# Linear attention's feed-forward: the last 64 gate and 64 up features in one product

## The chip, the core and the metric

The kernel runs on one core of a Trainium2 chip. The metric is device time in microseconds, the median of repeated executions; the kernel before takes 2683.72 us (three runs, 2682.7 to 2686.49). Five engines work side by side, each through its own list of instructions in order, and meet at semaphores: TensorE (PE in the profile, with PEld for its weight loads), VectorE (DVE), ScalarE (ACT), GpSimd (POOL) and SyncE (SP), which issues the transfers.

## The reference, cut to what matters

Two layers over 8 batches of 512 tokens with 256 features. The change touches the feed-forward at the end of the second layer's attention block, the gated linear attention:

```
HIDDEN = (D * 4 * 2 // 3 + 63) // 64 * 64        # D = 256, so 704
x = x + _gla(h, wq, wk, wv, gk_w1, gk_w2, gk_b, wg, gnorm_w, wo)
h2 = rmsnorm(x, ffn_norm_w)
ffn = jax.nn.silu(h2 @ w_gate) * (h2 @ w_up) @ w_down
return x + ffn
```

The 704 hidden features are five and a half blocks of 128.

## The kernel before

The stages run one after another: modulation, attention, mixture of experts, linear attention (`gla_stage`, some 1805 to 2348 us in the profile), sparse feed-forward. Every fp32 product of these stages is done as three (`products`, lines 64 to 66): operands are split into a high and a low half, and high x high, high x low and low x high are summed in PSUM.

In `gla_stage` the eight batches go through two lanes of buffers in turn. Each engine's list is written by hand as nine steps (`steps()`). In a step three batches overlap: `now` does its attention core, `back`, one batch older, its feed-forward, and `coming`, one younger, its projections; `back` and `coming` share a lane, and so its PSUM tiles X and Y.

The feed-forward is computed with features on the partitions and the 512 tokens as columns. The 704 features are padded with zeros to 768, six blocks c = 0 to 5:

- `gate_up(c)` (PE): 12 products of 512 columns, six for the gates into bank 0 of X, six for the ups into bank 1. For c > 0 it first waits for `hidden(c-1)`, which has read X.
- `activate(c)` (ACT, line 1981): silu of bank 0 into t2.
- `hidden(c)` (DVE, line 2185): t2 times bank 1, into t1. It signals `f_done`.
- `act_high(c)` (ACT, line 1989) rounds t1 to the high half, `act_low(c)` (POOL, line 1689) subtracts for the low half.
- `down(c)` (PE, line 1842): 12 products of 256 columns, summed over c in Y.

PE does `down(c-2)` ahead of `gate_up(c)`, with parts of `now`'s attention between the first blocks. Behind `gate_up(5)` it goes on with the first half of `now`'s outputs (`outputs`, lines 1800 and 1806), the transposes of `coming`'s rows into the same X (`turn_rows`, line 1716, which waits for `hidden(5)` of `back` and for `coming`'s rows from line 2069), then `down(4)`, `down(5)` and the second half of the outputs. VectorE does the roots and the row scalings of `coming` (line 2069) between `hidden(4)` and `hidden(5)`.

`SplitWeights` loads the weights in entries, one transfer each, into lane 1's unused buffers; once, during the first step, ACT rounds each entry to its high half (line 827) and VectorE subtracts for the low half (line 835, by the helper at line 71). PE's waits on `w.ready` count these entries.

Of the kernel before, what the change touches and what calls it, by code (L numbers as in the profile page):

```python
# [5 lines left out]
ALU = mybir.AluOpType  # L6
ACT = mybir.ActivationFunctionType
# [6 lines left out]
P = 128  # L14
B, S, D = 8, 512, 256
TILES = S // P
KD = D // P
# [43 lines left out]
def products(nc, out, still, moving, start, stop, **kw):  # L61


    nc.tensor.matmul(out, still[0], moving[0], start=start, stop=False, **kw)  # L64
    nc.tensor.matmul(out, still[0], moving[1], start=False, stop=False, **kw)  # L65
    return nc.tensor.matmul(out, still[1], moving[0], start=False, stop=stop, **kw)  # L66
# [186 lines left out]
class MoeFront:  # L253
# [4 lines left out]
    experts, wide, shared = 128, 1024, 256  # L258
    piece = 512
    entries = (("router", KD * experts), ("ex_down", D), ("sh_gate", KD * shared), ("sh_up", KD * shared),  # L260
               ("ex_gate", KD * wide), ("ex_up", KD * wide), ("sh_down", 2 * D))
# [1204 lines left out]
def gla_stage(nc, io, keep, front):  # L1466
# [4 lines left out]
    heads, hk, hv, chunk, rank = 8, 16, 32, 64, 16  # L1471
    keys, vals = heads * hk, heads * hv
    chunks = S // chunk
    inner = 768
    ki = inner // P
    gate_norm = 16.0
    rms_eps = 1e-6
    with ExitStack() as ctx:
        m = Alloc(nc, ctx, "gla")
        m.sems.extend(front.m.sems)  # L1480
        entries = [("g_o", KD * D), ("g_gate", KD * inner), ("g_up", KD * inner), ("g_down", ki * D)]
        low2 = m.sb("low2", [rank, keys])
        low_bias = m.sb("low_bias", [P, 1])
        norm_cols = front.norm_cols
# [103 lines left out]
        w = SplitWeights(nc, m, io, entries, lanes[1].area[:, 8192 - sum(n for _, n in entries):], ())  # L1588
# [8 lines left out]
        def steps():  # L1597


            def batch(n):  # L1600
                return (lanes[n % 2], n // 2) if 0 <= n < B else None

            return [(batch(j), batch(j - 1), batch(j + 1), batch(j + 2)) for j in range(B + 1)]

        @block.sync
        def _(sp):
# [28 lines left out]
            for now, back, _, _ in steps():  # L1635
                if now:
                    load_residual(*now)
                if back:
                    store(*back)
                if now and now[1] + 1 < B // 2:  # L1640
                    sp.wait_ge(now[0].x1_done.sem, now[0].x1_done.done(now[1]))
                    load_input(now[0], now[1] + 1)
# [4 lines left out]
        def _(pool):  # L1647
# [43 lines left out]
            for now, back, coming, later in steps():  # L1691
                if back:
                    act_low(*back, 0)
                if coming:
                    scale_rows(*coming)
                if back:
                    act_low(*back, 1)
                if coming:
                    shift_rows(*coming)
                if back:  # L1700
                    act_low(*back, 2)
                if now:
                    scale_gate(*now)
                if back:
                    for c in range(3, ki):
                        act_low(*back, c)

        @block.tensor
        def _(pe):
# [110 lines left out]

            def gate_up(ln, i, c):
                if c == 0:
                    pe.wait_ge(w.ready, w.count("g_up"))
                else:
                    pe.wait_ge(ln.f_done.sem, ln.f_done.after(i, c))
                for g, name in enumerate(("g_gate", "g_up")):
                    for k in range(KD):
                        if c == 0 and g == 0:
                            pe.wait_ge(ln.ht_ready.sem, ln.ht_ready.after(i, KD + k + 1))
                        col = k * inner + c * P  # L1830
                        mm = products(nc, ln.X[:, g, :], w.part(name, col, col + P),
                                      (ln.hT[0][:, k, :], ln.hT[1][:, k, :]), k == 0, k == KD - 1)
                mm.then_inc(ln.gu_done.sem, 1)
# [70 lines left out]
        def _(act):  # L1904
# [73 lines left out]
            def activate(ln, i, c):  # L1978
                act.wait_ge(ln.gu_done.sem, ln.gu_done.after(i, c + 1))
                at = slice((c % 2) * 512, (c % 2 + 1) * 512)  # L1980
                nc.scalar.activation(ln.t2[:, at], ln.X[:, 0, :], ACT.Silu).then_inc(ln.sg_done.sem, 1)

            def act_high(ln, i, c):
                act.wait_ge(ln.f_done.sem, ln.f_done.after(i, c + 1))
# [57 lines left out]
        def _(dve):  # L2042
# [133 lines left out]
            def hidden(ln, i, c):  # L2176
                dve.wait_ge(ln.sg_done.sem, ln.sg_done.after(i, c + 1))
                if c >= 2:

                    dve.wait_ge(ln.fl_done.sem, ln.fl_done.after(i, c - 1))  # L2180
                elif c == 0:

                    dve.wait_ge(ln.ht_ready.sem, ln.ht_ready.done(i))
                at = slice((c % 2) * 512, (c % 2 + 1) * 512)
                nc.vector.tensor_tensor(ln.t1[:].rearrange("p t d -> p (t d)")[:, at], ln.t2[:, at], ln.X[:, 1, :], ALU.mult).then_inc(ln.f_done.sem, 1)

            def sum_up(ln, i):
                dve.wait_ge(ln.down_done.sem, ln.down_done.done(i))
# [30 lines left out]
            for now, back, coming, later in steps():  # L2219
# [5 lines left out]
                if back:  # L2225
                    hidden(*back, 0)
# [3 lines left out]
                if back:  # L2230
                    hidden(*back, 1)
                if now:
                    own_blocks(*now, 1)
                if back:
                    hidden(*back, 2)
# [426 lines left out]
def build(nc, io):  # L2662
    with ExitStack() as ctx:
        k = Alloc(nc, ctx, "keep")
        keep = {"ident": k.sb("ident", [P, P]), "causal": k.sb("causal", [P, S]),
                "mod": k.sb("mod", [P, 2, MODS * KD, B])}
        Apart.passed = k.sem("passed")

        keep["raw_loaded"] = [k.counted(f"raw_loaded{n}", 16) for n in range(4)]
        modulation_stage(nc, io, keep)  # L2670
        left, right = ExitStack(), ExitStack()
        moe_front = MoeFront(nc, Alloc(nc, left, "moef"))
        attention_stage(nc, io, keep, moe_front)
        gla_front = GlaFront(nc, io, Alloc(nc, right, "glaf", "right"))
        moe_stage(nc, io, keep, moe_front, gla_front)
        left.close()
        gla_stage(nc, io, keep, gla_front)
        right.close()
        sparse_ffn_stage(nc, io, keep)


def layout(i):

    import numpy as np
    f = {}
    f["x"] = i["L0_attn_x"].reshape(B * S, D)

    def feature_major(w):
        return w.reshape(NH, DH, KD, P).transpose(3, 0, 2, 1).reshape(P, NH, KD * DH)

    f["wqk"] = np.stack([feature_major(i["L0_attn_W_Q"]), feature_major(i["L0_attn_W_K"])], axis=2)
    f["wv"] = i["L0_attn_W_V"].reshape(PAIRS, 2, DH, KD, P).transpose(4, 0, 3, 1, 2).reshape(P, PAIRS, KD * 2 * DH)
    f["wo"] = i["L0_attn_W_O"].transpose(2, 0, 1).reshape(P, PAIRS, 2 * D)
    for l in range(2):
        f[f"c{l}"] = i[f"L{l}_c"].T.reshape(KD, P, B).transpose(1, 0, 2).reshape(P, KD * B)
        f[f"wmod{l}"] = i[f"L{l}_wmod"]

    def rows(w):
        return w.reshape(-1, P, w.shape[1]).transpose(1, 0, 2).reshape(P, -1)

    def rivals_apart(w):
        return w.reshape(*w.shape[:-1], 2, P, 4).swapaxes(-1, -2)

    sp_in = np.stack([rivals_apart(i[f"L1_ffn_w_{n}"]) for n in ("gate", "up")])
    f["sp_in"] = sp_in.reshape(2, KD, P, 8, P).transpose(2, 3, 0, 1, 4).reshape(P, 8, 2 * KD * P)
    f["sp_down"] = rivals_apart(i["L1_ffn_w_down"].T).reshape(D, 8, P).transpose(2, 1, 0)
    ex = {"router": rows(i["L0_ffn_w_router"])}
    for n in ("gate", "up", "down"):
        ex[f"ex_{n}"] = rows(i[f"L0_ffn_w_{n}"])
        ex[f"sh_{n}"] = rows(i[f"L0_ffn_shared_w_{n}"])  # L2710
    f["g_q"], f["g_k"], f["g_o"] = (rows(i[f"L1_attn_w{n}"]) for n in "qko")
    f["g_vg"] = rows(np.concatenate([i["L1_attn_wv"], i["L1_attn_wg"]], axis=1))
    wide = 768
    for n in ("gate", "up"):
        f[f"g_{n}"] = rows(np.pad(i[f"L1_attn_w_{n}"], ((0, 0), (0, wide - 704))))
    f["g_down"] = rows(np.pad(i["L1_attn_w_down"], ((0, wide - 704), (0, 0))))
    f["gk_w1"] = rows(i["L1_attn_gk_w1"]).reshape(P, KD * 16)
    f["gk_w2"] = i["L1_attn_gk_w2"]
    f["gk_b"] = i["L1_attn_gk_b"].reshape(P, 1)
    f["norm_cols"] = np.stack([i["L1_attn_norm1_w"].reshape(KD, P).T, i["L1_attn_ffn_norm_w"].reshape(KD, P).T], axis=1)  # L2720
    f["gnorm"] = i["L1_attn_gnorm_w"].reshape(1, 32)
    f["moe_w"] = np.concatenate([ex[name] for name, _ in MoeFront.entries], axis=1)
    f["amplitudes"] = i["L0_ffn_amplitudes"]
    f["expert_scale"] = i["L0_ffn_expert_scale"].reshape(P, 1)
    return {n: np.ascontiguousarray(a) for n, a in f.items()}
# [23 lines left out]
```

## Time and profile before

| | |
|---|---|
| median of three runs | 2683.72 us |
| the profiled execution | 2682.99 us, span 2681.0 us, mean granted TensorE clock 0.966 |
| busy: PE / DVE / ACT / POOL | 91% / 72% / 48% / 13% of the span |
| the linear-attention stage | some 540 us, nine steps, most of about 60 us |

The span is the time from the first to the last instruction; about 2 us of an execution lie around it. A row of the order of time gives start and duration in us; matmuls are pipelined, so that consecutive ones overlap and their spacing is shorter than their duration. The granted clock is the share of full speed that TensorE had in a stretch, 1.00 for 2.4 GHz and 0.50 for 1.2 GHz.

### The profile page before, as it was taken

The page shows a single profiled execution, that of the slowest core. Times are in us where ns is not written, and L with a number is a line of the kernel's source. Part 1 is how long each engine was busy: PE and PEld are TensorE (multiplying, and loading weights), DVE is VectorE, ACT ScalarE, POOL GpSimd, SP SyncE. Part 2 cuts the span into 40 slices and gives each one's busy share as a digit, 9 for nine tenths or more (in the row PEclk, how much of TensorE's full clock was granted, in tenths as well). Part 3 has the DMA queues.
Part 4 walks back from the last instruction along what each step waited for, and adds up shares of the span by engine and source line. Part 5 has one row for each costly group of instructions (what it writes and reads, how often), then busy time and mean ns, then how long its engine had stood idle before and what let it go on. Part 6 is the DMA issues. An engine that isn't in the chain of part 4 may idle for free. (4 is left out here: it accounts for less than half of the span.)

```text
span 2681.0 us, 46235 instructions
## 1 busy us (share of the span) xinstructions
PE 2448.0 (91%) x15736; PEld 2131.1 (79%) x15736; DVE 1928.6 (72%) x4702; ACT 1283.4 (48%) x2866; POOL 340.8 (13%) x332
## 2 busy tenths in 40 slices
PE   4999999999999999999998999976999999659997
PEld 2898988989989899899897777864767777548886
DVE  4777777777777676777776777765777776369997
ACT  1555555555555555555554333324555454145552
POOL 4700000000000000000210233221222231110000
PEclk7999999999999999999999999987999999879999
DMA  4411102111121121111311101111010000021111
GB/s 140 139 61 67 56 39 81 47 47 72 55 72 48 47 73 47 55 65 55 101 58 34 32 29 51 35 58 62 30 42 31 31 30 19 18 96 34 52 36 44
DMA packets 82813, 146.68 MB, mean 55 GB/s; under 512 B 6368, under 2 KB 59888, under 8 KB 82304
## 3 DMA queue, kind: packets, MB, share of 16 engines
q1 hardware_dynamic: 79168, 133.62, 14.0%
q0 software_dynamic: 3520, 11.54, 1.5%
q8 instruction: 61, 1.00, 0.2%
q14 instruction: 64, 0.52, 0.1%
HBM read 61.15 MB, written 16.88 MB: 29 GB/s over the span
## 5 line engine op out<-in xcount | busy, mean ns | idle before, releaser
L647 ACT ACTIVATE att_probs<-att_probs,att_neg_top 128x128 f32<-128x128 f32 (+3 forms) x512 | 283.7, 555 | 304.9 <-DVE att_neg_top L737 301.7
L737 DVE CUSTOM_DVE_ANT_0 att_probs<-att_work,keep_causal 128x128 f32<-128x128 f32 (+3 forms) x512 | 229.0, 488 | 108.8 <-PE att_work L66 79.8
L64 PE MATMUL att_proj<-moef_first_hTh,att_staged 128*128 128x512 f32 x512 | 201.4, 393 | 8.9 <-DVE moef_first_hTl L71 6.6
L71 DVE TENSOR_TENSOR att_probs_tl<-att_work,att_probs_th 128x384 fp32r<-128x384 f32 (+1 forms) x384 | 206.1, 592 | 0.1
L66 PE MATMUL att_proj<-moef_first_hTh,att_staged 128*128 128x512 f32 x512 | 202.3, 395 | 0.0
L65 PE MATMUL att_proj<-moef_first_hTl,att_staged 128*128 128x512 f32 x512 | 201.9, 394 | 0.0
L627 ACT ACTIVATE att_qkTh<-att_proj 128x512 fp32r<-128x512 f32 x256 | 148.2, 587 | 87.2 <-PE att_proj L66 87.1
L535 PE MATMUL att_work<-keep_ident,att_probs 128*128 128x128 f32 x1280 | 165.1, 276 | 23.1 <-DVE att_probs L745 23.1
L659 ACT ACTIVATE att_probs_th<-att_work 128x384 fp32r<-128x384 f32 (+1 forms) x384 | 174.1, 532 | 14.9 <-PE att_work L535 14.7
L71 DVE TENSOR_TENSOR att_qkTl<-att_proj,att_qkTh 128x512 fp32r<-128x512 f32 x256 | 164.9, 682 | 20.5 <-ACT att_qkTh L627 20.5
L64 PE MATMUL att_work<-att_qkTh 128*128 128x128 f32 (+3 forms) x512 | 165.4, 323 | 13.8 <-DVE att_qkTl L71 11.8
L745 DVE TENSOR_SCALAR att_probs<-att_probs,att_inv_total 128x128 f32<-128x128 f32 (+3 forms) x512 | 170.8, 397 | 4.6
L65 PE MATMUL att_work<-att_qkTl,att_qkTh 128*128 128x128 f32 (+3 forms) x512 | 165.8, 324 | 0.0
L66 PE MATMUL att_z_ps<-att_probs_th,att_vl 128*128 128x512 f32 (+3 forms) x512 | 165.4, 323 | 0.0
L66 PE MATMUL att_work<-att_qkTh,att_qkTl 128*128 128x128 f32 (+3 forms) x512 | 164.8, 322 | 0.0
L65 PE MATMUL att_z_ps<-att_probs_tl,att_vh 128*128 128x512 f32 (+3 forms) x512 | 164.5, 321 | 0.0
L470 POOL CAST moef_arena<-att_raw 128x512 fp32r<-128x512 f32 x12 | 7.5, 622 | 1205.0 <-DMA att_staged<-moef_arena 1205.0
L535 PEld LDWEIGHTS att_work<-keep_ident,att_probs 128*128 128x128 f32 x1280 | 138.0, 141 | 27.7 <-DVE att_probs L745 27.4
L64 PE MATMUL att_z_ps<-att_probs_th,att_vh 128*128 128x512 f32 (+3 forms) x512 | 158.5, 309 | 0.5 <-DVE att_probs_tl L71 0.5
L557 PE MATMUL att_o_ps<-att_w_oh,att_zTh 128*128 (+1 forms) x512 | 149.8, 293 | 1.4 <-DVE att_zTl L71 1.4
L64 PE MATMUL att_proj<-att_w_vh,moef_first_hTh 128*128 (+1 forms) x512 | 149.7, 292 | 0.0
L66 PE MATMUL att_proj<-att_w_vh,moef_first_hTl 128*128 (+1 forms) x512 | 144.7, 283 | 0.0
(437 smaller groups left out, 7190.2 us busy)
## 6 DMA issues: line engine op xcount, KB each, us to landing
att_staged<-moef_arena SPq DMA_DIRECT2D x128, 512.0 KB, 2.9
att_x_in<-in_x_dram SPq DMA_DIRECT2D x8, 512.0 KB, 5.3
att_raw<-in_wqk_dram POOLq DMA_DIRECT2D x16, 256.0 KB, 3.2
att_x_res<-in_x_dram SPq DMA_DIRECT2D x8, 512.0 KB, 4.8
x<-att_raw SPq DMA_DIRECT2D x8, 512.0 KB, 3.3
moe_residual<-x SPq DMA_DIRECT2D x8, 512.0 KB, 4.6
x<-moe_y SPq DMA_DIRECT2D x8, 512.0 KB, 3.3
x<-gla_t SPq DMA_DIRECT2D x8, 512.0 KB, 2.9
```

The source lines that it names most:

```text
L64: nc.tensor.matmul(out, still[0], moving[0], start=start, stop=False, **kw)
L65: nc.tensor.matmul(out, still[0], moving[1], start=False, stop=False, **kw)
L66: return nc.tensor.matmul(out, still[1], moving[0], start=False, stop=stop, **kw)
L71: return nc.vector.tensor_tensor(out, whole, high.bitcast(F32), ALU.subtract)
L470: nc.gpsimd.tensor_copy(high, raw[:, n]).then_inc(front.high, 1)
L535: mm = nc.tensor.transpose(work[:, bank, c:c + P], probs[:, off[i] + j * P:off[i] + (j + 1) * P], ident[:])
L557: mm = nc.tensor.matmul(o_ps[:, t, :], zT[a][i][:, at], w_o[j][:, bass.ds(h, 1), :].rearrange("p o n -> p (o n)"), start=(first and t % 2 ...
L627: nc.scalar.activation(qkT[0][:, w], proj[:, w], ACT.Copy).then_inc(qk_high.sem, 1)
L647: nc.scalar.activation(row, row, ACT.Exp, bias=neg_top[:, i:i + 1], scale=-1.0, accum_out=total[:, i:i + 1]).then_inc(exp_done.sem, 1)
L659: nc.scalar.activation(probs_t[0][:, lo:hi], work[:, bank, 0:hi - lo], ACT.Copy).then_inc(pt_high.sem, 1)
L737: nc.vector.tensor_tensor_reduce(out=probs[:, off[i]:off[i + 1]], in0=work[:, bank, col:col + n], in1=keep["causal"][:, S - n:S], scale=-s ...
L745: ins = nc.vector.tensor_scalar(row, row, inv_total[:, i:i + 1], None, ALU.mult)
```

## The change

The padding goes. Five whole blocks remain, and a sixth holds the last 64 gates on its lower and the last 64 ups on its upper 64 features, made by one set of six products into bank 0 of X. For this block silu reads partitions 0 to 63 of bank 0 and writes partitions 64 to 127 of t2; `hidden(5)` multiplies these with partitions 64 to 127 of bank 0, into the upper half of t1. `act_high`, `act_low` and `down` still work on all 128 partitions; the lower 64 of block 5 then hold block 3's values, and the rows of `w_down` that meet them are zeros. The weights come in five entries instead of four (`g_gate` and `g_up` of 1280 columns each, `g_last` of 256), 4864 columns instead of 5120.

```diff
-    inner = 768
-    ki = inner // P
+    inner = 640
+    ki = inner // P + 1
+    half_unit = P // 2
...
-        entries = [("g_o", KD * D), ("g_gate", KD * inner), ("g_up", KD * inner), ("g_down", ki * D)]
+        entries = [("g_o", KD * D), ("g_gate", KD * inner), ("g_up", KD * inner), ("g_last", KD * P), ("g_down", ki * D)]
...
+        def upper(c):
+            return slice(half_unit if c == ki - 1 else 0, P)
...
             def gate_up(ln, i, c):
                 if c == 0:
-                    pe.wait_ge(w.ready, w.count("g_up"))
+                    pe.wait_ge(w.ready, w.count("g_last"))
                 else:
                     pe.wait_ge(ln.f_done.sem, ln.f_done.after(i, c))
+                if c == ki - 1:
+                    for k in range(KD):
+                        mm = products(nc, ln.X[:, 0, :], w.part("g_last", k * P, (k + 1) * P),
+                                      (ln.hT[0][:, k, :], ln.hT[1][:, k, :]), k == 0, k == KD - 1)
+                    mm.then_inc(ln.gu_done.sem, 1)
+                    return
...
-                nc.scalar.activation(ln.t2[:, at], ln.X[:, 0, :], ACT.Silu).then_inc(ln.sg_done.sem, 1)
+                gates = slice(0, half_unit if c == ki - 1 else P)
+                nc.scalar.activation(ln.t2[upper(c), at], ln.X[gates, 0, :], ACT.Silu).then_inc(ln.sg_done.sem, 1)
...
-                nc.vector.tensor_tensor(ln.t1[:].rearrange("p t d -> p (t d)")[:, at], ln.t2[:, at], ln.X[:, 1, :], ALU.mult).then_inc(ln.f_done.sem, 1)
+                on, bank = upper(c), 0 if c == ki - 1 else 1
+                nc.vector.tensor_tensor(ln.t1[:].rearrange("p t d -> p (t d)")[on, at], ln.t2[on, at], ln.X[on, bank, :], ALU.mult).then_inc(ln.f_done.sem, 1)
...
-    wide = 768
-    for n in ("gate", "up"):
-        f[f"g_{n}"] = rows(np.pad(i[f"L1_attn_w_{n}"], ((0, 0), (0, wide - 704))))
-    f["g_down"] = rows(np.pad(i["L1_attn_w_down"], ((0, wide - 704), (0, 0))))
+    gate, up, down = (i[f"L1_attn_w_{n}"] for n in ("gate", "up", "down"))
+    f["g_gate"], f["g_up"] = rows(gate[:, 0:640]), rows(up[:, 0:640])
+    f["g_last"] = rows(np.concatenate([gate[:, 640:], up[:, 640:]], axis=1))
+    f["g_down"] = rows(np.concatenate([down[0:640], np.zeros_like(down[640:]), down[640:]]))
```

PE's list in the second step, before: the second half of `gate_up(5)` of the back batch (its second bank), then the outputs, the transposes and the first down product (gla_0 and gla_1 are the two lanes, h and l the halves).

```order
L64 MATMUL gla_0_X<-gla_0_hTh,gla_weightsh 128x512
L65 MATMUL gla_0_X<-gla_0_hTl,gla_weightsh 128x512
L66 MATMUL gla_0_X<-gla_0_hTh,gla_weightsl 128x512
L64 MATMUL gla_0_X<-gla_0_hTh,gla_weightsh 128x512
L65 MATMUL gla_0_X<-gla_0_hTl,gla_weightsh 128x512
L66 MATMUL gla_0_X<-gla_0_hTh,gla_weightsl 128x512
L1800 MATMUL gla_1_Y<-gla_1_area 64x256 x2
L1806 MATMUL gla_1_Y<-gla_1_area 64x32 x16
L1800 MATMUL gla_1_Y<-gla_1_area 64x256 x2
L1806 MATMUL gla_1_Y<-gla_1_area 64x32 x16
L1716 MATMUL gla_0_X<-keep_ident,glaf_area 128x128 x8
L1842 MATMUL gla_0_Y<-gla_weightsh,gla_0_acth 128x256
```

The same place after the change, from the last product of `down(3)` on.

```order
L1856 MATMUL gla_0_Y<-gla_weightsh,gla_0_actl 128x256
L64 MATMUL gla_0_X<-gla_0_hTh,gla_weightsh 128x512
L65 MATMUL gla_0_X<-gla_0_hTl,gla_weightsh 128x512
L66 MATMUL gla_0_X<-gla_0_hTh,gla_weightsl 128x512
L64 MATMUL gla_0_X<-gla_0_hTh,gla_weightsh 128x512
L65 MATMUL gla_0_X<-gla_0_hTl,gla_weightsh 128x512
L66 MATMUL gla_0_X<-gla_0_hTh,gla_weightsl 128x512
L1806 MATMUL gla_1_Y<-gla_1_area 64x256 x2
L1812 MATMUL gla_1_Y<-gla_1_area 64x32 x16
L1806 MATMUL gla_1_Y<-gla_1_area 64x256 x2
L1812 MATMUL gla_1_Y<-gla_1_area 64x32 x16
L1722 MATMUL gla_0_X<-keep_ident,glaf_area 128x128 x8
```

Six products stand between `down(3)` and the outputs where there were twelve (the six shown before and six like them ahead of these); the order of the rest is as it was. In all PE has 48 products fewer, six in each batch.

VectorE's list at the same place, before: the end of `coming`'s root, the row scalings, `hidden(5)` and what follows it.

```order
L226 SCALAR_TENSOR_TENSOR glaf_rms_root<-glaf_rms_tmp,glaf_rms_root 128x4
L2069 TENSOR_SCALAR glaf_area<-glaf_pre,glaf_rms_root 128x256 x4
L2185 TENSOR_TENSOR gla_t<-gla_t,gla_X 128x512
L2079 SCALAR_TENSOR_TENSOR gla_hTl<-gla_X,glaf_norm_cols,gla_hTh 128x512 x2
L2190 TENSOR_TENSOR gla_t<-gla_Y,gla_h 128x1024
```

And after the change.

```order
L226 SCALAR_TENSOR_TENSOR glaf_rms_root<-glaf_rms_tmp,glaf_rms_root 128x4
L2084 TENSOR_SCALAR glaf_area<-glaf_pre,glaf_rms_root 128x256 x4
L2201 TENSOR_TENSOR gla_t<-gla_t,gla_X 64x512
L2094 SCALAR_TENSOR_TENSOR gla_hTl<-gla_X,glaf_norm_cols,gla_hTh 128x512 x2
L2206 TENSOR_TENSOR gla_t<-gla_Y,gla_h 128x1024
```

`hidden(5)` keeps its place behind the row scalings and works on 64 partitions instead of 128; nothing is moved past it.

## Rows read from the trace of the kernel before

**Rows 1.** The page's first section: busy time, share of the span, instructions.

```profile
PE 2448.0 (91%) x15736; PEld 2131.1 (79%) x15736; DVE 1928.6 (72%) x4702; ACT 1283.4 (48%) x2866; POOL 340.8 (13%) x332
```

**Rows 2.** Busy time by stretches: two steps, and one short stretch of slow clock.

```profile
core 0: us, PE busy (x) PEld busy (x) DVE busy (x) ACT busy (x) POOL busy (x), PEclk, DMA share, GB/s
1914.59:1975.07 60.48, 56.82 (x431) 43.18 (x431) 44.56 (x106) 30.92 (x57) 14.89 (x9) 0.97 0.10 34
1975.07:2034.82 59.75, 55.62 (x430) 42.24 (x430) 44.35 (x106) 30.69 (x57) 14.85 (x9) 1.00 0.10 34
...
1947.60:1952.70 5.10, 5.10 (x36) 3.31 (x33) 4.84 (x16) 4.65 (x7) 0.00 (x0) 0.67 0.00 0
```

**Rows 3.** Order of time, PE, the step from 1975 us (start us, duration us).

```profile
1975.07 0.51 PE L64 MATMUL gla_X<-gla_hTh,gla_weightsh 128*128 128x512 f32 x1
1975.41 0.40 PE L65 MATMUL gla_X<-gla_hTl,gla_weightsh 128*128 128x512 f32 x1
...
1977.72 0.40 PE L66 MATMUL gla_X<-gla_hTh,gla_weightsl 128*128 128x512 f32 x1
1978.04 0.65 PE L1800 MATMUL gla_Y<-glaf_area 128*64 128x256 f32 x4
...
1981.31 1.09 PE L1716 MATMUL gla_X<-keep_ident,gla_area 128*128 128x128 f32 x8
1982.16 0.37 PE L1842 MATMUL gla_Y<-gla_weightsh,gla_acth 128*128 128x256 f32 x1
```

**Rows 4.** Order of time, VectorE, the same step: hidden(4), the row scalings, hidden(5).

```profile
1974.33 0.68 DVE L2185 TENSOR_TENSOR gla_t<-gla_t,gla_X 128x512 f32<-128x512 f32 x1
...
1978.09 1.14 DVE L2069 TENSOR_SCALAR gla_area<-gla_pre,glaf_rms_root 128x256 f32<-128x256 f32 x4
1979.14 0.68 DVE L2185 TENSOR_TENSOR gla_t<-gla_t,gla_X 128x512 f32<-128x512 f32 x1
```

**Rows 5.** Order of time, ACT and POOL, the same step.

```profile
1978.15 0.60 ACT L1981 ACTIVATE gla_t<-gla_X 128x512 f32<-128x512 f32 x1 [2.47 <-PE gla_X L66]
1979.86 0.63 ACT L1989 ACTIVATE gla_acth<-gla_t 128x512 fp32r<-128x512 f32 x1 [1.11 <-DVE gla_t L2185]
1982.01 1.27 ACT L1915 ACTIVATE gla_hTh<-gla_X,glaf_norm_cols 128x512 fp32r<-128x512 f32 x2 [1.52 <-PE gla_X L1716]
...
1980.57 1.27 POOL L1689 TENSOR_TENSOR gla_actl<-gla_t,gla_acth 128x512 fp32r<-128x512 f32 x1 [3.52 <-ACT gla_acth L1989]
```

**Rows 6.** Order of time, all engines, the last batch's block 5.

```profile
2338.62 0.28 PE L1842 MATMUL gla_Y<-gla_weightsh,gla_acth 128*128 128x256 f32 x1
...
2342.19 0.39 PE L1842 MATMUL gla_Y<-gla_weightsh,gla_acth 128*128 128x256 f32 x1 [2.03 <-POOL gla_actl L1689]
...
2338.81 0.60 ACT L1981 ACTIVATE gla_t<-gla_X 128x512 f32<-128x512 f32 x1 [2.46 <-PE gla_X L66]
...
2339.45 0.69 DVE L2185 TENSOR_TENSOR gla_t<-gla_t,gla_X 128x512 f32<-128x512 f32 x1 [3.76 <-ACT gla_t L1981]
...
2340.87 1.26 POOL L1689 TENSOR_TENSOR gla_actl<-gla_t,gla_acth 128x512 fp32r<-128x512 f32 x1 [3.15 <-ACT gla_acth L1989]
```

**Rows 7.** Tile X: gate and up products (durations in ns: min/median/max).

```profile
L64 PE MATMUL gla_X<-gla_hTh,gla_weightsh x192: 388/396/764, 1891.3 to 2337.9; 128*128 128x512 f32 x192
```

**Rows 8.** Groups by line and shape, 1950 to 2250 us (busy us, mean ns).

```profile
L1976 ACT ACTIVATE gla_hTh<-gla_X 128x1024 fp32r<-128x1024 f32 x5 | 5.0, 1006 | 0.0
...
L1919 ACT ACTIVATE gla_area<-gla_X 16x512 f32<-16x512 f32 x3 | 1.8, 587 | 0.2
...
L2190 DVE TENSOR_TENSOR gla_t<-gla_Y,gla_h 128x1024 f32<-128x1024 f32 x5 | 6.1, 1225 | 5.4 <-PE gla_Y L1842 5.4
```

**Rows 9.** Order of time, the start of the stage: weight split, first transposes.

```profile
1854.51 5.69 DVE L71 TENSOR_TENSOR gla_weightsl<-gla_area,gla_weightsh 128x512 fp32r<-128x512 f32 x4
1858.45 1.75 DVE L71 TENSOR_TENSOR gla_weightsl<-gla_area,gla_weightsh 128x1536 fp32r<-128x1536 f32 x1
...
1862.70 2.12 PE L1716 MATMUL gla_X<-keep_ident,gla_area 128*128 128x128 f32 x8 [2.17 <-DVE gla_area L2069]
```

## The prediction

> **What bounds the kernel now.** I read the page first: TensorE is busy 91% of the span, more than any other engine [rows 1]. That alone says little, because the work that changes lies in one stage, the linear attention, from about 1805 to 2348 us. So next I read its busy time in stretches that each run from one batch's last gate/up block to the next one's. Such a step lasts 60.48 us at a granted clock of 0.97 and 59.75 us at 1.00, with PE busy 56.82 and 55.62 us of it [rows 2]: the stage is TensorE's, at 93%, with VectorE behind at 44.5 us. Then the order of time around a last block (c = 5). In the step from 1975 us, PE starts its 12 products at 1975.07, starts the twelfth at 1977.72 and goes straight into the outputs of the other lane at 1978.04, the transposes at 1981.31 and the down products at 1982.16 [rows 3]. None of these rows names a releaser: on this stretch nothing but the length of PE's own work decides when the next piece begins. From the second product on they follow each other every (1977.72 - 1975.41) / 10 = 0.231 us; a row's 0.40 us is the length of one pipelined product, not its share of the time.
>
> **The change part by part.** Six of the 12 products of block 5 go, in each of 8 batches; blocks 0 to 4 stay. PE's list shows that and nothing else moved. The saving on PE is 6 x 0.231 = 1.39 us a batch, 11.1 us in all, while PE is what is late. Whether it stays late must be asked for three kinds of step.
>
> Six steps (back batches 0 to 5) look like that of 1975 us. Behind the shorter block the outputs wait for nothing new; the transposes wait for hidden(5), the VectorE product of block 5. VectorE doesn't get to it sooner: it stands behind the root and the four row scalings, which begin at 1978.09 and end at 1979.23, and runs from 1979.14 to 1979.82 [rows 4]. The silu before it moves 1.39 us earlier, from 1978.15 [rows 5], and simply waits longer for its reader. PE would now come to the transposes at 1981.31 - 1.39 = 1979.92. A release takes 0.06 us: hidden(4) ended at 1974.33 + 0.68 = 1975.01 and PE began at 1975.07 [rows 3, 4]. So hidden(5) lets it go at 1979.88. The old slack of 1.43 us is used up but for 0.04. If PE does arrive first, it pays a restart as well: after a wait the second product began 0.34 us behind the first, not 0.231 [rows 3], 0.11 us. I take half of that, 0.05 x 6 = 0.3 us lost. What is late next holds too: ACT's rounding of block 5 ends at 1979.86 + 0.63 = 1980.49, and the next operand, which began 0.70 us behind the transposes [rows 3, 5], would begin at 1980.62; POOL's low half ends at 1981.84 [rows 5], and down(5) needs it only behind the 12 products of down(4), which start at 1982.16 - 1.39 = 1980.77 and, at half the columns and so half of 0.231 us each, last some 1.4 us, to 1982.2. VectorE sits idle until PE delivers there. So all but the allowance passes on.
>
> Back batch 6 has no transposes behind it: 1.39 us. Back batch 7 runs alone, and its chain is bare: silu 2338.81, hidden(5) 2339.45, POOL 2340.87, down(5) at 2342.19 after an idle 2.03 us [rows 6]. All start 1.39 us earlier, and down(4), at 2338.62, has 2.03 us of idle behind it; 1.39 us.
>
> The unknown is a silu that reads partitions 0 to 63 and writes 64 to 127, and a product on the upper 64. No row here has either. From below: a 16-partition ACT copy of 512 columns takes 587 ns, so fewer partitions gain nothing against 0.60 us [rows 5, 8]. From above, the nearest dearer rows are those of 1024 columns, 1006 ns on ACT and 1225 ns on VectorE [rows 8], +0.41 and +0.54 us. I take no change, 0.60 and 0.68, since the row of 16 partitions is the nearer kind. At the upper end silu is still hidden in six steps (its old place left it 0.4 us, the new one 1.8), hidden(5) makes PE wait 0.54 - 0.04 + 0.11 = 0.61 us in each, 0.6 at most in batch 6, 0.95 in batch 7: 5.2 us.
>
> At the start the low halves of the weights lie on the path: VectorE splits them from 1854.51 to about 1860.1, and PE then waits 2.17 us for the rows VectorE makes after them [rows 9]. They go from 5120 to 4864 columns, in five instructions instead of four. By 1.75 us for 1536 columns [rows 9] and 0.68 for 512 [rows 4], a column costs 1.04 ns and an instruction 0.15 us: 256 x 1.04 ns - 0.15 = 0.12 us gained, and at least 0, as consecutive ones overlap. The extra load on SP's queue and the extra rounding on ACT lie before a wait that VectorE ends, so they cost nothing; without that cover, an instruction more is some 0.2 us, once.
>
> **The sum:** 11.1 + 0.1 - 0.3 = 10.9 us. The profiled execution took 2682.99 us, 1.99 of it around its span of 2681.0; less 10.9 gives 2672.1. The median of the runs is 0.73 above that execution, so I forecast 2672.8 us for a median.
>
> Where products follow each other, the Trainium skill's page "TensorE: Matmul & The Clock Gate", section "Back-to-back issue gap", gives about 131 ns for a 512-column product in a stream of weight loads and products. By it the change would save an estimated 48 x 0.131 = 6.3 us; this trace differs with 231 ns, and the measurement decides.
>
> **The rivals.** (B) VectorE takes over the step. For: only 0.04 us of slack is left in six of eight steps, and the product there is of a new kind. The smallest case is a hidden(5) that can't begin until the row scalings have ended, 1979.23 instead of 1979.14 [rows 4]: PE then waits 0.09 - 0.04 + 0.11 = 0.16 us a step, 6 x 0.16 = 1.0 us instead of the 0.3 allowed, 2673.5. The dear case is the upper bound above: 11.2 - 5.2 = 6.0 us saved, 2677.7. Against: its 512 columns are what every other hidden() takes 0.68 us for.
> The Trainium skill's page "VectorE: DVE Perf Modes", section "Two Vector instructions with no wait between them", holds an instruction back until all earlier ones have finished when its operands start in another group of 32 partitions than those before it, which is what hidden(5) would do. It speaks against this change, by the smallest case of B; no run here shows it so far.
>
> (C) The gain is handed back, inside the step or by the clock. For: PE does wait later in each step, and the clock fell to 0.67 in one stretch at 1947.60 [rows 2], which cost that step 60.48 - 59.75 = 0.73 us; steps of another length may meet such falls up to six times instead of the two or so of now, 2.9 us, or never, a gain of 1.5. Against: the engines that PE waits for later (ACT's rounding, VectorE's head roots) themselves start from PE's products, so they move along; and 2.9 us is no 10.9. To lose all, a load or a store would have to end last, and none is named in the steps. Then about 2683.
>
> (D) Slower. The shifted silu and product are done in four passes, 4 x 0.60 and 4 x 0.68 us: hidden(5) 2.04 us later costs 2.04 - 0.04 + 0.11 = 2.11 us in seven steps, and silu and product 1.80 + 2.04 in the last, 18.6 us in all; 11.2 - 18.6 is 7.4 us lost, 2691. It decides from a hidden(5) of about 2.0 us, where 8 x 1.3 us more eat the whole gain. Against: no row has more than 1.2 us for twice the columns.
>
> That the change doesn't do what it says is ruled out by the instruction lists: 48 products fewer.
>
> **How the numbers follow.** The forecast 0.62, B 0.23, C 0.10, D 0.05. A measurement of this kernel tells no less than 0.2% from no change, 5.4 us: faster means below 2678.4. The forecast and nearly all of B (0.21) lie there: faster 0.83. C and the dearest of B are no change, 0.12; D is slower, 0.05. The range starts at 2669: from the median 2683.72 the whole 11.2 us, 1.5 for steps without clock falls and the 1.0 by which the lowest run of before lay under its median give 2670.0, rounded out by one. It ends at 2680, B's dear case, 2677.7, with 2.3 of the 2.9 us of clock falls. It leaves out most of C, and D.
>
> **What would show it.** In the gate/up products' group of tile X, 192 of each kind [rows 7] become 176. The last block has 6 products, and its transposes start about 0.1 us behind the end of hidden(5); if they name hidden(5) as releaser, B is at work and the gap tells its price. hidden(5) at 64 x 512 takes 0.68 us and silu 0.60; a longer one is B or D. Steps last 58.4 us at a granted clock of 1.00; if they last 59.7, C has happened, and the wait that has grown by 1.4 us names the place. I am wrong if hidden(5) or any wait behind it grows by more than a few tenths.

## The result, and the profile after

The changed kernel took 2674.16 us (median of 6 runs, 2671.35 to 2677.90) against 2685.10 us (6 runs, 2681.84 to 2688.84) of the kernel before: a ratio of 0.996 with a 95% interval of 0.9947 to 0.9974, 10.9 us less (7.0 to 14.2 us by the interval). The forecast was 2672.8 us in a range of 2669 to 2680, and 10.9 us less. Measured twice more, in the experiments below, it gave 2673.36 and 2672.82 us, both at a ratio of 0.9954 (0.9941 to 0.9967 and 0.9942 to 0.9966).

In the profiled execution (2672.13 us, span 2670.4) the page and the group of tile X show the six products less that each batch was to lose; before they read 15736 and 192 [rows 1, 7].

```profile
PE 2437.3 (91%) x15688; PEld 2122.1 (79%) x15688; DVE 1928.8 (72%) x4703; ACT 1282.8 (48%) x2867; POOL 340.4 (13%) x332
...
L64 PE MATMUL gla_X<-gla_hTh,gla_weightsh x176: 388/396/765, 1891.1 to 2326.4; 128*128 128x512 f32 x176
```

The steps of the stage, from one batch's last gate/up block to the next one's (columns as in [rows 2]: stretch and its length, busy time of PE, PEld, DVE, ACT and POOL, granted clock, DMA share, GB/s): the first two, the fifth and the last.

```profile
1914.40:1972.79 58.39, 54.12 (x424) 41.13 (x424) 44.47 (x106) 30.68 (x57) 14.88 (x9) 1.00 0.11 35
1972.79:2031.31 58.52, 54.40 (x424) 41.20 (x424) 44.44 (x106) 30.68 (x57) 14.85 (x9) 1.00 0.11 35
2148.20:2207.15 58.95, 55.38 (x424) 41.92 (x425) 44.68 (x106) 30.92 (x57) 14.90 (x9) 0.97 0.11 34
2265.44:2325.59 60.15, 43.86 (x323) 35.65 (x323) 20.50 (x44) 12.67 (x26) 7.72 (x6) 0.80 0.06 20
```

The other three last 58.35, 58.54 and 58.29 us. Against 60.48 us at a clock of 0.97 and 59.75 at 1.00 [rows 2], and 60.35, 59.75, 59.68, 59.49 and 61.65 for the rest of before, each is shorter by 0.7 to 2.1 us; PE's busy time goes from 55.62 to 54.40 in a step at full clock, VectorE's stays at 44.4.

The order of time on PE and VectorE in the second step. It answers to [rows 3] and [rows 4].

```profile
1972.79 0.50 PE L64 MATMUL gla_X<-gla_hTh,gla_weightsh 128*128 128x512 f32 x1
...
1974.05 0.40 PE L66 MATMUL gla_X<-gla_hTh,gla_weightsl 128*128 128x512 f32 x1
1974.37 0.65 PE L1806 MATMUL gla_Y<-glaf_area 128*64 128x256 f32 x4
...
1977.72 1.09 PE L1722 MATMUL gla_X<-keep_ident,gla_area 128*128 128x128 f32 x8
1978.57 0.36 PE L1856 MATMUL gla_Y<-gla_weightsh,gla_acth 128*128 128x256 f32 x1
...
1975.81 1.14 DVE L2084 TENSOR_SCALAR gla_area<-gla_pre,glaf_rms_root 128x256 f32<-128x256 f32 x4
1976.98 0.69 DVE L2201 TENSOR_TENSOR gla_t<-gla_t,gla_X 64x512 f32<-64x512 f32 x1
```

Two things are to be seen. From the first product of block 5 to the outputs of the other lane it is 1.58 us where it was 2.97: 1.39 us less, the size forecast. From the outputs to the transposes it is 3.35 us where it was 3.27. The row scalings end at 1975.81 + 1.14 = 1976.95 and `hidden(5)` starts at 1976.98, 0.03 us behind that end; before it started 0.09 us ahead of it [rows 4]. That is so in all six full steps. It ends at 1977.67, and the transposes start 0.05 us later.

The span is 10.6 us shorter, and this is where it went. Batch 0 comes to its block 5 0.19 us earlier (1914.59 to 1914.40). The six steps from there give 359.50 - 351.04 = 8.46 us, the last step 61.65 - 60.15 = 1.50. Then the last batch, and what lies behind the stage, below.

```profile
2327.91 0.69 DVE L2201 TENSOR_TENSOR gla_t<-gla_t,gla_X 64x512 f32<-64x512 f32 x1 [2.38 <-ACT gla_t L1996]
2329.35 1.26 POOL L1695 TENSOR_TENSOR gla_actl<-gla_t,gla_acth 128x512 fp32r<-128x512 f32 x1 [1.79 <-ACT gla_acth L2004]
2330.66 0.38 PE L1856 MATMUL gla_Y<-gla_weightsh,gla_acth 128*128 128x256 f32 x1 [1.37 <-POOL gla_actl L1695]
```

From block 5's first product to down(5) it is 5.07 us (from 2325.59) where it was 6.45: 1.38 us. The rest of the span, behind down(5), lasted 339.74 us against 338.81: 0.93 us given back. 0.19 + 8.46 + 1.50 + 1.38 - 0.93 = 10.6.

### The profile page after: what moved, and what is told of

It reads as the page before. It is cut to its first block and busy times, and to the rows that moved or that the text cites. A ratio compares the mean times of both kernels' runs of the same rounds, so it can differ in the third digit from the quotient of the medians.

```text
span 2670.4 us, 46143 instructions
## 1 busy us (share of the span) xinstructions
PE 2437.3 (91%) x15688; PEld 2122.1 (79%) x15688; DVE 1928.8 (72%) x4703; ACT 1282.8 (48%) x2867; POOL 340.4 (13%) x332
## 5 line engine op out<-in xcount | busy, mean ns | idle before, releaser
L71 DVE TENSOR_TENSOR att_zTl<-att_z_ps,att_zTh 128x512 fp32r<-128x512 f32 x128 | 88.3, 690 | 78.3 <-ACT att_zTh L636 77.3
```

The costliest lines, as they stand in the source:

```text
L71: return nc.vector.tensor_tensor(out, whole, high.bitcast(F32), ALU.subtract)
```

## What the experiments tell

The change takes away products and shifts an operation to other partitions, so the first runs ask where the gain is, and the next ones what the shift costs.

### The products again

`twelve` makes the six packed products twice and keeps all else of the change.

```diff
-                    for k in range(KD):
-                        mm = products(nc, ln.X[:, 0, :], w.part("g_last", k * P, (k + 1) * P),
+                    for bank in (1, 0):
+                        for k in range(KD):
+                            mm = products(nc, ln.X[:, bank, :], w.part("g_last", k * P, (k + 1) * P),
```

> The changed kernel, but the last block makes its six packed products twice, first into one bank of the tile and then into the other, so that PE has 12 products again; everything else of the change (packed weights, the low halves' layout, silu and hidden(5) on the upper partitions, the start) stays. Theory 1: the six products are the whole gain. Then the block gets 1.39 us longer again, the wait of the transposes for hidden(5) goes, a step lasts 59.7 us at a granted clock of 1.00, and the time is within 0.5 us of the kernel before, 10.5 to 11 us over the changed one. Theory 2: part of the gain comes from elsewhere (start, narrower silu and product, clock): that part stays, and the time lies clearly under the kernel before.

Measured: 2685.92 us against 2685.89 of before, ratio 1.0 (0.9991 to 1.001). Two steps at full clock, and VectorE's rows from the step between them:

```profile
1919.17:1978.88 59.71, 55.42 (x430) 42.22 (x430) 44.47 (x106) 30.68 (x57) 14.89 (x9) 1.00 0.11 34
2039.21:2098.85 59.64, 55.34 (x431) 42.15 (x431) 44.48 (x106) 30.69 (x57) 14.86 (x9) 1.00 0.10 34
...
1981.91 1.14 DVE L2085 TENSOR_SCALAR gla_area<-gla_pre,glaf_rms_root 128x256 f32<-128x256 f32 x4
1983.08 0.69 DVE L2202 TENSOR_TENSOR gla_t<-gla_t,gla_X 64x512 f32<-64x512 f32 x1
```

With twelve products the step is that of before, 59.7 us: theory 1, the products are the whole gain, as far as an interval of some 2.5 us either way can tell. Here too `hidden(5)` starts 0.03 us behind the scalings (1983.05), and it costs nothing, since it ends at 1983.77 and PE comes to the transposes only at 1985.13.

### Five products fewer still

`one` makes a single product and leaves out the rest of that block's sum, which says whether PE still sets the length of a step.

```diff
-                    for k in range(KD):
-                        mm = products(nc, ln.X[:, 0, :], w.part("g_last", k * P, (k + 1) * P),
-                                      (ln.hT[0][:, k, :], ln.hT[1][:, k, :]), k == 0, k == KD - 1)
+                    mm = nc.tensor.matmul(ln.X[:, 0, :], w.part("g_last", 0, P)[0], ln.hT[0][:, 0, :], start=True, stop=True)
```

> The last block makes only one product instead of six: it leaves out five sixths of the sum over the hidden dimension of that block, all else as in the changed kernel. PE has 5 x 0.231 = 1.16 us a batch less. Theory 1: in six of eight steps VectorE (root, row scalings, hidden(5)) now ends the wait of the transposes, so nothing more is to be had there: PE waits about 1.2 us at the transposes, the steps keep their 58.4 us, and only batches 6 and 7 gain, 2.3 us in all. Theory 2: PE alone bounds the step: 8 x 1.16 = 9.2 us less. In between, if VectorE's own chain moves along with an earlier start of the outputs, in part.

Measured: 2672.78 us, 0.9952 (0.9937 to 0.9968), so nothing under the changed kernel that the runs can tell. Two full steps and the last (counted here from the start of `hidden(4)`, 0.7 us ahead of block 5), then the second step's rows on PE and VectorE:

```profile
1977.97:2036.38 58.41, 53.10 (x421) 40.23 (x420) 44.40 (x106) 30.67 (x56) 14.84 (x9) 1.00 0.10 35
2036.38:2094.68 58.30, 52.88 (x421) 40.23 (x421) 44.47 (x106) 30.68 (x56) 14.87 (x9) 1.00 0.11 35
2272.02:2331.01 58.99, 42.73 (x319) 34.79 (x318) 20.49 (x45) 12.67 (x25) 7.74 (x6) 0.80 0.06 21
...
1982.87 0.69 DVE L2199 TENSOR_TENSOR gla_t<-gla_t,gla_X 64x512 f32<-64x512 f32 x1
...
1983.62 0.33 PE L1722 MATMUL gla_X<-keep_ident,gla_area 128*128 128x128 f32 x1 [1.14 <-DVE gla_t L2199]
```

At a clock of 1.00 the steps keep their length, 58.2 to 58.5 us in four of the six (the first lasted 59.04 at 0.97, the fifth 60.67 at 0.94), although PE is busy 1.3 us less in them. What was taken off stands as a wait in front of the transposes, 1.14 us, and now the trace names its cause, `hidden(5)`. Of the steps only the last, whose block 5 has no transposes behind it, got shorter, by 60.15 - 58.99 = 1.16 us, at the same clock of 0.80. Theory 1: the six full steps have changed hands, and the change stopped just where VectorE takes over.

### What holds hidden(5)

`full` lets `hidden(5)` work on all 128 partitions; the lower 64 rows meet zeros in the down weights.

```diff
-                on, bank = upper(c), 0 if c == ki - 1 else 1
+                on, bank = slice(0, P), 0 if c == ki - 1 else 1
```

> The VectorE product of the last block, hidden(5), is taken over all 128 partitions instead of the upper 64 (the lower half multiplies stale finite values by gates and meets zero rows of the down weights). In the changed kernel hidden(5) began 0.03 us behind the end of the row scalings in all six full steps, where before it began 0.09 us ahead of that end. Theory 1, the hold: the 0.12 us come from operands that start on another partition than those of the instruction ahead. Then hidden(5) here begins again about 0.09 us ahead of the end of the scalings, PE goes from the outputs to the transposes in 3.27 us instead of 3.34, a step gets about 0.07 us shorter, and the time falls by 0.4 to 0.7 us against the changed kernel. Theory 2, that hidden(5) is late because of the earlier place of its silu or of something else that the shorter block moves: it begins 0.03 us behind the scalings here too, and the time stays. At one stroke against the kernel before: about 11.4 us less by theory 1, about 10.9 by theory 2.

Its second step on VectorE and PE:

```profile
1974.76 1.14 DVE L2084 TENSOR_SCALAR gla_area<-gla_pre,glaf_rms_root 128x256 f32<-128x256 f32 x4
1975.81 0.68 DVE L2201 TENSOR_TENSOR gla_t<-gla_t,gla_X 128x512 f32<-128x512 f32 x1
...
1976.62 1.09 PE L1722 MATMUL gla_X<-keep_ident,gla_area 128*128 128x128 f32 x8
```

Twice the partitions, and it starts 0.09 us ahead of the scalings' end (1975.90), as before the change. The transposes come 3.27 us behind the outputs (1973.35) again, 4.87 us behind block 5's first product instead of 4.93. So the mechanism of theory 1 is there. Theory 2, the earlier silu, falls: silu stands at its new place here (1973.45) and `hidden(5)` isn't held, while in `twelve` it stood behind twelve products and `hidden(5)` was held. Steps at a clock of 1.00 last 58.12 to 58.38 us; a step of the same place is some 0.1 us shorter than in the changed kernel. Of that, 0.06 us stands at the transposes. The second step has 0.09 more, and this is not the hold's: from the first product of `down(4)` to the next outputs PE took 2.91 us here (from 1977.46) and 3.00 in the changed kernel (from 1978.57), but 2.91 in a repeat of the changed kernel and 3.00 in one of `full` (`again` and `full_2`, below). The times, 2672.84 us against 2673.36 on the same chip, differ by 0.5 us, as forecast, but 0.5 us is less than the runs can tell (intervals 0.9939 to 0.9967 and 0.9941 to 0.9967).

`narrow` bears on the same question, and on another way to drop the padding: 12 products with 64-column weights, gates and ups both on the lower partitions.

```diff
-                    for k in range(KD):
-                        mm = products(nc, ln.X[:, 0, :], w.part("g_last", k * P, (k + 1) * P),
+                    for bank, on in ((0, 0), (1, half_unit)):
+                        for k in range(KD):
+                            mm = products(nc, ln.X[0:half_unit, bank, :], w.part("g_last", k * P + on, k * P + on + half_unit),
...
-                on, bank = upper(c), 0 if c == ki - 1 else 1
+                on, bank = upper(c), 1
```

> The other way to drop the padding: the last block's 64 gates and 64 ups by 12 products with 64-column weights, each into the lower 64 partitions of its own bank, and silu and hidden(5) on the lower 64 partitions; no partition shift. Theory 1: a product's time goes by the 512 columns that are moved, not by the width of its weights. Then the 12 products still follow each other every 0.231 us, the steps last 59.7 us, and the time is that of the kernel before within 0.5 us. Theory 2: half-width weights make a product cheaper (a weight load of half the columns): the block is shorter by up to half, 1.39 us, and the time falls by up to 11 us.

```profile
1973.67 1.14 DVE L2085 TENSOR_SCALAR gla_area<-gla_pre,glaf_rms_root 128x256 f32<-128x256 f32 x4
1974.72 0.68 DVE L2202 TENSOR_TENSOR gla_t<-gla_t,gla_X 64x512 f32<-64x512 f32 x1
...
1970.92 0.39 PE L65 MATMUL gla_X<-gla_hTl,gla_weightsh 128*64 128x512 f32 x1
...
1973.21 0.39 PE L66 MATMUL gla_X<-gla_hTh,gla_weightsl 128*64 128x512 f32 x1
```

64 partitions that begin at partition 0 are not held either: 0.09 us ahead of the scalings' end (1974.81). So it is the first partition, not their number. And the products follow each other every (1973.21 - 1970.92) / 10 = 0.229 us with half the weight columns, where it was 0.231 with all [rows 3]: a product's price goes with the columns that pass (the twelve of `down(4)`, with 256 columns, follow every 0.115 us in the kernel before, the second at 1982.36 and the twelfth at 1983.51), and these zeros drop out of it only when products do. Theory 2 falls. Theory 1's time, within 0.5 us of before, missed by the medians: 2680.61 us, 5.3 under the kernel before, and 2682.39 when measured again (below). The ratio, 0.9989 (0.9977 to 1.0001), says some 3 us and doesn't exclude none. The rows show 2 us: from block 5's first product (1970.64) to the outputs (1973.52) it is 2.88 us for 2.97, 0.7 us in eight batches, and none of its six steps had a clock under 1.00, where before had two, 1.3 us.

### A better place for it

`first` puts `hidden(5)` ahead of the row scalings.

```diff
-                    root_norm(coming[0], coming[0].hn, coming[0].pre, rms1_root, coming[0].hn_done)
...
                     hidden(*back, 5)
+                    root_norm(coming[0], coming[0].hn, coming[0].pre, rms1_root, coming[0].hn_done)
```

> hidden(5) is put ahead of the four row scalings in VectorE's order, still on the upper 64 partitions. Theory 1: with the shorter block, VectorE's place of hidden(5) ends the wait of the transposes in six steps by some 0.07 us each, whatever delays it there. Then hidden(5) ends more than 1 us before PE comes to the transposes, PE goes from the outputs to them in 3.27 us, and the time falls by 0.4 to 0.7 us against the changed kernel; the row scalings, which begin at most 0.85 us later, are not waited for. Theory 2: PE isn't held by hidden(5) at all, the 0.07 us are the outputs' own: nothing changes. Theory 3: the scalings that are now late hold up PE's next rows: a step gets longer by up to 0.85 us, 5 us in all.

Measured: 2678.73 us, 5.4 over the changed kernel on the same chip (ratios to before 0.9971, 0.996 to 0.9983, and 0.9954). Theory 1 held for what it spoke of: the transposes begin 3.27 us behind the outputs. But they then stop, and theory 3 with its wait for the scalings decides. From the same step, VectorE's last scaling, POOL's low half of block 5, and PE's transposes:

```profile
1981.28 1.36 DVE L2084 TENSOR_SCALAR gla_area<-gla_pre,glaf_rms_root 128x256 f32<-128x256 f32 x1
...
1981.19 1.29 POOL L1695 TENSOR_TENSOR gla_actl<-gla_t,gla_acth 128x512 fp32r<-128x512 f32 x1 [2.48 <-ACT gla_acth L2004]
...
1981.62 0.55 PE L1722 MATMUL gla_X<-keep_ident,gla_area 128*128 128x128 f32 x3
1982.69 0.77 PE L1722 MATMUL gla_X<-keep_ident,gla_area 128*128 128x128 f32 x5 [0.53 <-DVE gla_area L2084]
```

The fourth scaling takes 1.36 us; each of the other three takes 0.35. It begins 0.09 us after POOL's operation and ends 0.16 us after that one's end. An earlier `hidden(5)` brings block 5's rounding and POOL's low half earlier too, onto the scalings. In all six steps the four scalings last 2.15 us instead of 1.14, down(4) starts 1.59 us behind the transposes instead of 0.85, and the first two steps, at full clock, last 58.98 and 59.11 us where they lasted 58.39 and 58.52. Six times 0.6 us are 3.6 of the 5.4. The Trainium skill's page "SBUF — State Buffer", section "SBUF: two separate sides", has GpSimd and a VectorE instruction that runs in a two-port mode, or has two SBUF inputs, share one pair of ports by an exclusive lock, kept for a whole instruction. The order of these two rows agrees. Whether the scalings are of that kind no row shows, and that the lock is the cause wasn't tested by moving POOL's operation alone.

`both` joins the two edits: ahead of the scalings, and on all partitions.

> Both edits: hidden(5) on all 128 partitions, and ahead of the row scalings. If the only loss of the changed kernel in the full steps is the wait of the transposes for hidden(5), this equals either edit alone (0.4 to 0.7 us under the changed kernel), since each of them alone takes the wait away. If the partition switch costs something beyond that place (the instruction behind hidden(5) switches back too), this is the fastest of the four, by 0.1 us a batch or less.

Measured: 2669.99 us, 0.9944 (0.993 to 0.9958), and again, with the rows shown, 2668.41 us, 0.9941 (0.9929 to 0.9953). Both medians are the lowest here, but their intervals overlap those of the changed kernel and of `full`.

```profile
1975.80 0.69 DVE L2201 TENSOR_TENSOR gla_t<-gla_t,gla_X 128x512 f32<-128x512 f32 x1
1976.41 1.13 DVE L2084 TENSOR_SCALAR gla_area<-gla_pre,glaf_rms_root 128x256 f32<-128x256 f32 x4
...
1977.23 1.44 POOL L1695 TENSOR_TENSOR gla_actl<-gla_t,gla_acth 128x512 fp32r<-128x512 f32 x1 [2.46 <-ACT gla_acth L2004]
...
1977.67 1.09 PE L1722 MATMUL gla_X<-keep_ident,gla_area 128*128 128x128 f32 x8
1978.51 0.37 PE L1856 MATMUL gla_Y<-gla_weightsh,gla_acth 128*128 128x256 f32 x1
```

The scalings are no longer held: they start 0.08 us before the end of `hidden(5)` instead of 0.03 behind. So the fourth one is already under way when POOL comes, and now POOL takes 1.44 us instead of 1.29; it ends at 1978.67, 1.3 us before down(5) at 1979.97. The move alone loses, with the other edit it doesn't; that each edit alone would give what both do was wrong, since the expectation left POOL out.

### How much of the small differences is the execution's

Differences of 0.5 us call for knowing what a kernel's own runs differ by. The changed kernel beside its variants:

> The changed kernel once more, on the same chip and in the same rounds as the three variants: about 10.9 us under the kernel before, a ratio near 0.996. Its difference from its first measurement tells what tenths of a microsecond can be read from the times; what a step saves is read from the traces.

Measured: 2673.36 us, 12.8 under the kernel before, a ratio of 0.9954; the first measurement had 10.9 and 0.996. So a difference of 2 us between medians says little.

And a second round, since two profiles ran early ahead of all changed work:

> Once more, with other chip time: in its first profile this kernel reached the first conversion of the expert weights on POOL, a point at 1258 us that lies ahead of all changed work and is the same program in every kernel here, 3 us earlier than the changed kernel (1260.4 and 1261.7 us in two profiles). Theory 1, an accident of the execution: here it reaches it at 1260 to 1262 us, and its time equals that of the variant with hidden(5) on all partitions alone. Theory 2, something that goes with the build: 1258 us again, and 2 to 3 us of its lower median belong to that and not to its edits.

> Once more: 12 products with 64-column weights. In its first profile the steps lasted what they last in the kernel before, and yet its median lay 5 us under it; like the variant with both edits it came to the common point at 1258 us 3 us early. Theory 1, an accident of the execution: the point lies at 1260 to 1262 us here and the median within 2 us of the kernel before. Theory 2, it goes with the build: 1258 us again and a median 3 to 5 us under the kernel before, which then is no gain of the narrow weights.

> Once more, beside the others: hidden(5) on all 128 partitions. By its steps (58.1 to 58.4 us at a granted clock of 1.00, against 58.3 to 58.55 of the changed kernel) 0.1 us in each of six, 0.6 us in all under the changed kernel; with what the clock makes of a run, between 0 and 3 us under it.

> The changed kernel beside these three, in the same rounds: the common point at 1260 to 1262 us, 10 to 13 us under the kernel before.

The common point came at 1260.45 us for `both_2`, 1260.99 for `narrow_2`, 1259.16 for `full_2` and at 1258.22 for `again_2`: theory 1, the early start goes with the execution. So the expectation for `again_2` missed there. The times were, in this order, 2668.41, 2682.39 (0.9991, 0.9981 to 1.0002), 2671.44 (0.9949, 0.9935 to 0.9962) and 2672.82 us; theory 1's 2 us for `narrow_2` are nearly met, with 2.4. `full_2` lies 1.4 us under the changed kernel and `again_2` 12.0 under before, as expected. `both_2` missed the other half of its theory 1, the time of `full_2`: it lies 3.0 us under it, with overlapping intervals.

What scatters a kernel's times by 10 us shows in the clock: of the 51 runs of before beside the experiments, those with a mean granted clock of 0.966 took 2679.9 to 2683.8 us, those with 0.961 took 2686.9 to 2690.2. In the stage it is the steps with 0.97 instead of 1.00, two of six in the profile of before, one in that of after, none in both of `full` and of `narrow`, none to two in the others; the fifth step of the changed kernel, with one, took 58.95 us in its first profile and 58.32, without one, in the repeat. Not all of it is clock: one step of `both`'s first profile took 58.91 us at 1.00, 0.5 more than in its second, and what held it up is open. The last step has such a place as well. Here are five microseconds of it, the changed kernel first, then `full`, both the same distance behind hidden(4) of the batch before:

```profile
2304.71:2309.71 5.00, 3.59 (x12) 2.37 (x12) 0.69 (x1) 1.23 (x2) 1.23 (x1) 0.84 0.00 0
```

```profile
2302.30:2307.30 5.00, 3.59 (x18) 2.77 (x17) 0.69 (x1) 1.44 (x3) 1.29 (x1) 1.00 0.00 0
```

In the 25 us ahead of these PE had long gaps in its work, the longest 6.5 and 5.1 us in both, and the granted clock was between 0.50 and 0.84 in each 5 us of either, most of it at the lower level, 1.2 GHz. In `full` it was back at 2.4 GHz by the start of this stretch, and the step lasted 58.78 us instead of 60.15. All three profiles of the changed kernel have the late return, both of `full` the early one, those of `both` one each. So `both` gains 0.06 us at the transposes in each of six steps by its rows, and most of the rest of its 3.4 and 4.4 us under the changed kernel goes with the clock: eight of its 12 runs had a mean of 0.967 or 0.968, and none of the changed kernel's 18 was above 0.966. Whether its edits bring that about, or chance, is open.

## Why the prediction came out

**The term that carries it held.** Six products at 0.231 us were to save 1.39 us a batch; block 5 got shorter by 1.39 in the full steps and its chain by 1.38 in the last batch, and `twelve`, with the products back, gains nothing that its interval (0.9991 to 1.001) can tell. The estimate from the Trainium skill's page "TensorE: Matmul & The Clock Gate", section "Back-to-back issue gap", 6.3 us, is off here: the rows measured 231 ns a product where it has 131.

**The order on VectorE did not hold.** I took `hidden(5)` to start where it did, 0.09 us ahead of the scalings' end, with 0.04 us of slack left on PE. It started 0.03 us behind: 0.12 us later. The smallest case of rival B is what happened, in all six steps: `hidden(5)` waited for the end of the scalings. That is also what the rule says that I had cited against the change, from the Trainium skill's page "VectorE: DVE Perf Modes", section "Two Vector instructions with no wait between them"; `full` and `narrow` agree with it that the start partition decides, here 64 or 0. I had given it a chance of 0.23 with the dear cases, too little for a rule that named exactly this instruction.

**Its price was smaller than B's.** B's 0.16 us a step were 0.09 - 0.04 + 0.11, the last a restart of PE. The wait measured 0.12 - 0.04 = 0.08 us, and no restart came on top: transposes to down(4) took 0.85 us before and after. Six such waits are 0.4 to 0.5 us where the forecast had allowed 0.3 for something else. That is why a step that failed cost the forecast nothing that can be measured. That forecast and result agree in 10.9 us to the tenth is luck: the interval runs from 7.0 to 14.2 us, and the repeats gave 12.8 and 12.0. And the releaser that I said would show B isn't named on the 0.05 us gap; it is named in `one`, where the wait is 1.14 us.

**The dear cases did not come.** The shifted silu takes 0.59 us and the shifted product 0.69, against the 0.60 and 0.68 that I took; neither the upper bound (+0.41 and +0.54 us) nor D's four passes.

**The start** gave a little more than the 0.12 us worked out: the split of the weights takes 5.49 us in five instructions, against 5.69 in four [rows 9]. The 0.19 us by which batch 0 came earlier agree, but bear little: in the second repeat the changed kernel came there at 1916.89, 2.5 us later than here.

```profile
1854.40 5.49 DVE L71 TENSOR_TENSOR gla_weightsl<-gla_area,gla_weightsh 128x512 fp32r<-128x512 f32 x5
```

**C: part was lent by the clock.** The six steps gave 8.46 us. Six times the 1.31 us by which block 5 to transposes got shorter are 7.9. Three of the steps gave back 0.09 each at the down products (3.00 us where before has 2.91). The rest, 0.9 us, goes with the clock: before has two steps at 0.97, 60.48 and 60.35 us where `twelve` has 59.71 and 59.64 at 1.00, and after has one, 58.95 where its repeat has 58.32. Behind the stage 0.93 us went back. Whether the change has a part in any of these isn't shown; with the 0.1 us that the last step gave over its 1.39 they nearly cancel, and that is luck too.

## What to carry to other kernels

Before a piece of work is cut from the bound engine, count how far the next engine in line is behind it: here there were 1.43 us, the hold took 0.12 of them and the cut 1.39, and five more products would have been cut for nothing in six of the eight batches. A shift to other partitions has a price on VectorE in the order of its list, not in the length of the operation; if the other rows meet zeros anyway, all partitions can be taken (0.06 us a step here, too little for the times to show). And when an operation is moved earlier, follow its readers too: moving `hidden(5)` alone sent POOL's work onto the scalings and lost 0.6 us a step.

## What the runs showed of the hardware that I had not expected

- A VectorE operation that starts on partition 64 behind one on partition 0 begins 0.03 us after that one's end; one that starts on partition 0, whether over 64 or 128 partitions, begins 0.08 to 0.09 us ahead of it. That is 0.12 us.
- A 128x256 scaling on VectorE took 1.36 us instead of 0.35 while POOL worked on a 128x512 product, and POOL's product 1.44 instead of 1.29 us when the scaling was there first.
- Weights of 64 columns instead of 128 left a 512-column product at 0.229 us, against 0.231.
